# Both tiles' probability transposes in a row on TensorE, with the half projection between them moved in front, in a four-layer graph network

## The diff under test

In TensorE's loop order one letter A moves ahead of the C in front of it. The steps in question ran A6 A7 C8 A8 C9 A9 C10 C11 and now run A6 A7 A8 C8 C9 A9 C10 C11. The orders of the other engines, the head and the tail stay as they are.

```diff
 ORDER = {
-    "pe": "BABBDBCADBCDXCDBCBCACABCDBBDABDAACACACCAADAADCA",
+    "pe": "BABBDBCADBCDXCDBCBCACABCDBBDABDAAACCACCAADAADCA",
```

## The program it belongs to

```python
x = _layernorm(x + L0_gnn(x, adj, ...))      # four heads: attn @ (x @ W_h), elu
x = _layernorm(x + L1_gnn(x, adj, ...))
x = _layernorm(x + L2_gnn(x, adj, ...))
x = _layernorm(x + L3_gnn(x, adj, ...))

def L1_gnn(h, adj, Wq, bq, Wk, bk, Wv, bv, Wo, bo):
    q, k, v = (split_heads(h @ W.T + b) for W, b in ((Wq, bq), (Wk, bk), (Wv, bv)))   # 8 heads of 32
    scores = einsum('bhqd,bhkd->bhqk', q, k) / sqrt(32)
    scores = where(adj == 0, -inf, scores)
    attn = softmax(scores)
    out = einsum('bhqk,bhkd->bhqd', attn, v)
    return merge_heads(out) @ Wo.T + bo
```

## The kernel as it stood

| | |
|---|---|
| time, median of 3 runs (lowest to highest) | 1361.58 us (1360.19 to 1361.78) |
| time of the profiled execution | 1363.11 us |
| its span | 1361.3 us |
| granted TensorE clock, mean | 0.990 |
| TensorE matmul busy | 1268.1 us, 93% |
| TensorE weight load busy | 1170.9 us, 86% |
| VectorE busy | 1115.4 us, 82% |
| ScalarE busy | 882.2 us, 65% |
| GpSimd busy | 558.6 us, 41% |
| mean of one projection matmul of a head (L1140, 128x256) | 282 ns |

### Its profile

The page is one execution under the profiler, slowest core; times in us unless marked ns, Lnnn a source line. Parts: engine busy times, 40 slices in busy tenths (PEclk is TensorE's granted clock), DMA queues, the critical chain, the costliest instruction groups (busy, mean ns, idle before and its releaser), DMA issues. The chain is left out here.

```text
span 1361.3 us, 39402 instructions
## 1 busy us (share of the span) xinstructions
PE 1268.1 (93%) x13786; PEld 1170.9 (86%) x13786; DVE 1115.4 (82%) x2781; ACT 882.2 (65%) x2695; POOL 558.6 (41%) x507
## 2 busy tenths in 40 slices
PE   7887999999999999999999999999999999998876
PEld 5676889999898999998989999999899999998764
DVE  6357788888988888889888888898888888986764
ACT  3445766766677667766776767667767676676532
POOL 3223444444434444444344444443444444433320
PEclk9899999999999999999999999999999999999989
DMA  7111111111111111110111111111111111010000
GB/s 191 32 31 29 29 42 37 32 32 41 29 40 42 42 35 34 31 42 27 42 42 42 34 35 31 42 27 42 42 42 31 38 31 42 27 43 20 21 13 16
DMA packets 58767, 51.99 MB, mean 38 GB/s; under 512 B 4625, under 2 KB 58449, under 8 KB 58737
## 3 DMA queue, kind: packets, MB, share of 16 engines
q1 hardware_dynamic: 58242, 50.88, 13.1%
q0 software_dynamic: 496, 0.73, 0.3%
HBM read 39.01 MB, written 8.39 MB: 35 GB/s over the span
## 5 line engine op out<-in xcount | busy, mean ns | idle before, releaser
L541 POOL TENSOR_TENSOR heads_lo<-work,heads_hi 128x512 fp32r<-128x512 f32 x128 | 169.3, 1333 | 193.8 <-ACT heads_hi L686 193.4
L897 DVE TENSOR_SCALAR work<-work 128x256 f32<-128x256 f32 x256 | 167.8, 706 | 4.7 <-ACT work L694 2.7
L1139 PE MATMUL psum<-share,w_heads_hi 128*128 128x256 f32 x512 | 157.7, 308 | 6.7 <-DVE share L945 4.2
L1139 PE MATMUL psum<-w_out_hi,heads_hi 128*128 128x258 f32 x512 | 150.3, 294 | 3.7 <-POOL heads_lo L541 3.7
L1140 PE MATMUL psum<-w_out_lo,heads_hi 128*128 128x258 f32 x512 | 145.1, 283 | 0.0
L1141 PE MATMUL psum<-w_out_hi,heads_lo 128*128 128x258 f32 x512 | 144.5, 282 | 0.0
L1140 PE MATMUL psum<-share,w_heads_hi 128*128 128x256 f32 x512 | 144.5, 282 | 0.0
L1141 PE MATMUL psum<-share,w_heads_lo 128*128 128x256 f32 x512 | 144.5, 282 | 0.0
L677 ACT ACTIVATE work<-psum 128x512 f32<-128x512 f32 x128 | 76.0, 594 | 73.4 <-PE psum L1141 73.4
L883 DVE BATCH_NORM_STATS2 work<-work 128x6 f32<-128x256 f32 x320 | 119.1, 414 | 3.2
L692 ACT ACTIVATE work<-work,eps 128x2 f32<-128x2 f32 x160 | 46.5, 291 | 98.9 <-DVE work L888 98.9
(11 more groups left out here) (211 smaller groups left out, 4547.8 us busy)
## 6 DMA issues: line engine op xcount, KB each, us to landing
work<-x_dram SPq DMA_DIRECT2D x64, 256.0 KB, 2.8
work<-xT_dram SPq DMA_DIRECT2D x32, 256.0 KB, 2.7
x_swapped<-x_dram SPq DMA_DIRECT2D x64, 128.0 KB, 3.0
out_dram<-work SPq DMA_DIRECT2D x32, 256.0 KB, 2.2
qkv<-qkv SPq DMA_DIRECT2D x64, 64.0 KB, 2.1
work<-w_heads_dram SPq DMA_DIRECT2D x4, 256.0 KB, 4.0
qkv<-w_out_dram SPq DMA_DIRECT2D x1, 1024.0 KB, 8.6
work<-w_dram SPq DMA_DIRECT2D x2, 256.0 KB, 5.0
```

What stands on the lines that cost most here:

```text
L541: po.tensor_tensor(ht[1][:, C * h:C * h + C, :], hf[h % 2], ht[0][:, C * h:C * h + C, :].bitcast(F32), ALU.subtract).then_inc(ht_lo, 1)
L897: add[t](ve.tensor_scalar(dst[:, t, :], src[:, t, :], mv[:, t, 0:1], rs[:, t, 0:1], ALU.subtract, ALU.mult))
L1139: te.matmul(out, lhs[0], rhs[0], start=start, stop=False)
```

## Measured

The kernel needs nearly the same time, 0.45% more.

| | before | changed |
|---|---|---|
| time, median (lowest to highest), 8 runs each | 1360.87 us (1359.46 to 1364.88) | 1366.77 us (1362.98 to 1372.72) |
| ratio, 95% interval | | 1.0045 (1.0029 to 1.006) |
| span of the profiled execution | 1361.3 us | 1365.4 us |
| its time | 1363.11 us | 1367.23 us |
| granted TensorE clock, mean | 0.990 | 0.991 |

The changed kernel was compared with the kernel before twice more, further down. There its median was 1365.19 us and then 1398.57 us.

What follows compares the result with a forecast made beforehand. TensorE, busy 93% of the span, was taken to bound the loop. 28 x 0.23 = 6.4 us of later messages, less a little absorbed by later waits, gave 5.9 us more: 1367.5 us, range 1363.6 to 1369.6.

Steps and rivals of the forecast that it cites:

- ScalarE's copies start 0.23 us later in each iteration: Layer 2 probability copies out of PSUM: transposes start near 668.70, so the first copy starts near 669.34 instead of 669.11.
- The pair of copies takes 1.26 us, before and after: ScalarE's two probability copies: the pair still takes 1.26 us, so layer 2's messages start 0.23 us later; 28 times, 6.4 us.
- Nothing takes the delay back: After layer 2's messages: later matmuls and the next head's exponential move along; only a little is absorbed, leaving 5.9 us.
- the saved switch: Half projection no longer follows a switch from transposes (first matmul 0.36 us against 0.28): some 0.08 us saved, spent waiting for ScalarE.

Runs made afterwards that it cites:

- the guarded kernel before: Kernel before, with GpSimd in the loop waiting before its first head subtraction until VectorE has written layer 4's probabilities: 1362.35 us, ratio 0.9992.
- the guarded changed kernel: Changed kernel, with GpSimd in the loop waiting before its first head subtraction for VectorE's layer 4 probabilities: 1364.57 us, later 1365.23 us.

## Looking back

### Why the prediction was right on the time and wrong on the way there

The forecast was 1367.5 us, 5.9 us over the 1361.6 known then; measured were 1366.8 us, 5.9 us over 1360.9. The direction and the time came out. The sum behind them did not, and most of the 5.9 us has a cause that it doesn't name. That the two figures agree is luck: the same two kernels differed by 1.5 us in one later comparison and by 35.2 us in another.

**The main cause of the measured time is a race between VectorE and GpSimd that the changed kernel loses in some iterations.** VectorE's second write of layer 4's probabilities (an fp32 `tensor_scalar`, 0.28 us) and GpSimd's first head subtraction (1.29 us) start within 0.03 us of each other in every iteration. If the write is the one held up, it takes 1.40 us and the iteration 1.96 us more. The first trace of the changed kernel has two such iterations, which make 3.9 us; that of the kernel before has none, and their spans differ by 4.1 us. (The traced run took 1367.2 us, close to the median; of the other seven no trace exists.) In a third comparison the plain changed kernel took 1398.6 us, with 16 of 28 iterations lost in its trace, and 1365.2 us with GpSimd made to wait for the write. In the second comparison the changed kernel lost no iteration in its trace and took 1365.2 us, 1364.6 with that wait; the kernel before with the same wait took 1362.4. So without the race 2.2 of the 5.9 us are left, and of these a part goes with the clock: those runs of the changed kernel had a mean granted clock of 0.9895, the others 0.9919. By a line fitted to time against clock over the kernels with that wait (0.78 us less for each 0.001 more), the two orders differ by 0.6 us at an equal clock.

*ScalarE's copies start 0.23 us later in each iteration.* Right: from the messages of one iteration to the first copy of the next it was 37.54 us in the kernel before and 37.78 in the changed one. The first copy now starts 0.64 us after the first transpose; before, it started right behind ScalarE's earlier work.

*The pair of copies takes 1.26 us, before and after, so TensorE waits the whole 0.23 us longer, 28 times, 6.4 us in all.* This is the step that failed. The row "1.26 us x2" of the kernel before was read as two copies back to back. It wasn't: the second copy started 0.66 us after the first, and the second tile's transposes, started at 669.14, ended at 669.74, just before it. With both tiles ready, the second copy starts 0.49 us after the first and the pair takes 1.08 us, so before it had waited for them. The second copy alone, in the kernel before (its first at 669.11) and in the changed one (its first at 631.64):

```profile
669.78 0.60 ACT L762 ACTIVATE pt<-psum 128x512 f32<-128x512 f32 x1
...
632.13 0.59 ACT L762 ACTIVATE pt<-psum 128x512 f32<-128x512 f32 x1
```

So 0.17 of the 0.23 us came back, and the loop's usual period grew by 0.06 us: 1.6 us over the loop instead of 6.4. A count above x1 in a merged row says nothing about gaps between its members; two copies of 0.60 us that overlap take less than 1.26. The page "ScalarE: Activation LUTs" of the Trainium skill says, in the section "What ACT_TABLE_LOAD costs", that back-to-back ACTIVATEs overlap by about 93 ns; the trace agrees, since copies of 0.60 us start 0.49 us apart.

*Nothing takes the delay back, and the saved switch is spent waiting.* Held, for what is left of the delay: the longer period is there in every ordinary iteration. With both transposes in a row but in front of the half projection, and GpSimd made to wait, the period fell to 38.83 us, TensorE's wait for the copies vanished from the loop, and the kernel took 1358.4 us. So the late place of the transposes was rightly called a cost; its price was four times too high.

*What the prediction left out.* It asked which waits the moved steps would lengthen, and not which unsynchronized neighbours they would shift against each other. The two were that close in the trace of the kernel before: the second write started about 1.582 us after the messages' first matmul and GpSimd 1.591 us, the write first in 28 of 28, and GpSimd took 1.42 us there instead of its own 1.29. In the changed kernel these are 1.564 and 1.589. One iteration of the kernel before, whose first such matmul starts at 670.52 (both writes are in the first row):

```profile
671.90 0.48 DVE L1110 TENSOR_SCALAR work<-work 128x128 f32<-128x128 f32 x2
...
672.11 1.43 POOL L541 TENSOR_TENSOR heads_lo<-work,heads_hi 128x512 fp32r<-128x512 f32 x1 [3.90 <-ACT heads_hi L686]
```

On this, the page "SBUF — State Buffer" of the Trainium skill says in its section "Who interferes with whom" that VectorE and GpSimd share a pair of ports as an exclusive lock: a `tensor_scalar` in a mode that uses both of VectorE's port pairs contends with GpSimd for it, whoever issues first has it for the whole instruction, and the other blocks until then. The trace agrees that one engine holds up the other: VectorE's 0.28 us become 1.40, until just after GpSimd's end. The sizes fit less well. A write that began its 0.28 us of work only at GpSimd's end would end 0.28 us after it; it ends 0.08 us after. GpSimd, when it is the one held up, is 0.13 us longer, where waiting for the write's recorded end (1.86 us after the matmul) and then working 1.29 us would make it 0.27 us longer. Nor does the recorded order of the starts decide: the write is recorded first in the lost iterations too. That the ports are what the two contend for was not tried by itself.

*What stays open.* Whether the changed order is bound to lose more often isn't settled. Taking the runs more than 2 us above what that line gives for their clock, the changed kernel had 7 of 8, 0 of 10 and 5 of 6 in three comparisons, by up to 39 us; the kernel before had 6 of 33 and 1 of 11 in the last two, by up to 8.3 us. No trace of those runs exists, so whether they are lost races too is not known. The shares and the sizes both point to the change, but one comparison of three shows nothing of it, with a ratio of 1.0011 (0.9993 to 1.0028). Nor do the recorded starts tell a lost iteration from a won one: in the trace with 16 lost, the write starts 0.022 us before GpSimd in both kinds. Why a lead of 0.004 to 0.010 us won every race in the trace of the kernel before, while in the changed kernel 18 iterations with a lead of 0.021 to 0.023 us were lost and others with the same lead won, was not found. Nor is it settled how much of the 2.2 us without the race is the order's own: the loop is 1.5 us longer at full clock in both traces, the line over the clock gives 0.6 us for the whole kernel, and the mean clock of the changed order was lower in the second comparison (0.9895 and 0.9897 against 0.9916 and 0.9919) but hardly in the third (0.9908 and 0.9900 against 0.9906).

### What to carry to other kernels

Before trusting a merged row as work, ask whether its members waited in between: if the input of the second comes just before it starts, the row holds a wait, and a later but complete input costs less than the shift of the first start. And where a tuned loop has a VectorE `tensor_scalar` from SBUF to SBUF next to a GpSimd operation, order the two by a semaphore if they start close together. The semaphore cost nothing that could be measured here (0.9992, 0.9978 to 1.0006), and without it one and the same kernel took 1365.2 us in one comparison and 1398.6 us in another.

### What the runs showed of the hardware

One program on one core of one chip, at the same mean granted clock of 0.991, took 1364.5 us in one run and 1402.1 us in another. The trace of a neighbouring run of 1396.2 us shows where 31.5 us of such a difference lie: in 16 iterations in which VectorE's write was held up beside GpSimd's subtraction, though the write is recorded as starting 0.022 us ahead in these and in the others alike.

The granted clock is at half speed for stretches of 3.4 to 10.2 us in the head and the tail. Four of the five traces of the changed order (plain or guarded) have one such stretch of 3.4 us about 1264 us in, behind the loop; the fifth does not, and neither do the three traces of the other two orders. A window around it (its start and end, its length, the busy us of TensorE, its weight loads, VectorE, ScalarE and GpSimd, the clock, DMA share and GB/s), the guarded kernel before first:

```profile
1220.00:1290.00 70.00, 61.87 (x661) 56.69 (x660) 51.08 (x133) 39.15 (x117) 25.49 (x23) 1.00 0.08 20
```

And the guarded changed kernel:

```profile
1220.00:1290.00 70.00, 62.77 (x656) 57.45 (x656) 50.70 (x132) 39.39 (x117) 25.09 (x22) 0.98 0.08 20
```

Behind the loop these two take 147.0 and 147.5 us. One such stretch lowers the mean clock of the whole kernel by 0.0012 (half of 3.4 us over 1362), which by the fitted 0.78 us for each 0.001 would be an estimated 1.0 us. Whether it comes from the change or by chance was not tried.
